# Combining two expert outputs on three engines, in one block with the second modulation

### What is the reference?

```python
# layer 0, second half: each token has 2 of 8 experts, with gates mult
x = x + gb * _L0_ffn_ref(h, ...)          # y = g0 * expert_a(h) + g1 * expert_b(h), then times gb of the batch
# layer 1, modulation
mod = (_silu(L1_c) @ L1_wmod).reshape(16, 6, 1, -1)
sa, ca, ga, sb, cb, gb = (mod[:, k] for k in range(6))
ga = (2 * (ga >= 0) - 1) * jnp.maximum(jnp.abs(ga), 0.25)      # gb likewise
h = _layernorm(x) * (1 + ca) + sa
```

### Which lines change?

The four steps of the combination are given to three engines: ScalarE multiplies the first row by its gate (Copy activation with a scale per partition), VectorE multiplies the second row by its gate and adds, GpSimd multiplies by gb, and VectorE adds into X, one batch later than the sum it belongs to. All 32 loads are issued by SyncE. The Fori loops are unrolled. The functions for this are handed to `modulation`, which places them among its own instructions: on ScalarE batches 0 to 2 ahead of Silu, 3 to 9 behind the modT copies, and 10 to 15 behind the gaB copies; on VectorE batches 0 to 3 ahead of the eight linked operations and the rest behind them. One block and one semaphore release with barrier fall away. gaB and gbN are allocated earlier, and the ring of one-hot tiles in the routing stage is 6 deep instead of 8.

```diff
-        def modulation(tag, c_in, w_in, first, gates, gb_rows=None):
+        def modulation(tag, c_in, w_in, first, gates, gb_rows=None, loads=None, scaled=None, sums=None, gated=None):
...
                 def _(sp):
...
+                    if loads is not None:
+                        loads(sp)
...
                 def _(pool):
...
                     pool.memset(rstd[:, 0:1], 0.0).then_inc(s_cst, 1)
+                    if gated is not None:
+                        gated(pool)

                 def _(act):
+                    if scaled is not None:
+                        scaled(act, 0, 3)
                     act.wait_ge(s_in, 16 * 2)
                     act.activation(sT[:, :], cT[:, :], ACT.Silu).then_inc(s_silu, 1)
...
                         act.activation(modT[:, n, :], bank[2][:, 32 * n:32 * n + B], ACT.Copy,
                                        bias=1.0 if n % 2 == 0 else 0.0).then_inc(s_cp, 1)
+                    if scaled is not None:
+                        scaled(act, 3, 10)
...
                             act.activation(gates[g][1][:, 4 * q:4 * q + 4, :].rearrange("p b d -> p (b d)"),
                                            bank[3 + n % 2], ACT.Copy).then_inc(s_out, 1)
+                    if scaled is not None:
+                        scaled(act, 10, B)

                 def _(dve):
                     ch = Chain(dve, s_dve, 8)
+                    if sums is not None:
+                        sums(dve, 0, 4)
...
                         nc.vector.tensor_copy(gb_rows[:, :], modN[:, GB * D:(GB + 1) * D])
+                    if sums is not None:
+                        sums(dve, 4, B)
...
-                OH = 8
+                OH = 6
...
+                def loads(sp):
+                    for b in range(B):
+                        par = b % RING
+                        if b >= RING:
+                            sp.wait_ge(s_use, b - RING + 1)
+                        for k in range(2):
+                            sp.dma_start(yg[:, par, k * NT:(k + 1) * NT, :], pairs[:, k * ALL + b * NT:k * ALL + (b + 1) * NT, :])\
+                                .then_inc(s_g[2 * par + k], 16)
+
+                def scaled(act, lo, hi):
+                    for b in range(lo, hi):
+                        par = b % RING
+                        act.wait_ge(s_g[2 * par], 16 * (b // RING + 1))
+                        if b >= RING:
+                            act.wait_ge(s_sum, b - RING + 1)
+                        for i in range(NT):
+                            last = act.activation(acc[:, par, i, :], yg[:, par, i, :], ACT.Copy,
+                                                  scale=gates[:, 0, b * NT + i:b * NT + i + 1])
+                        last.then_inc(s_one, 1)
+
+                def sums(dve, lo, hi):
+                    def residual(b):
+                        dve.wait_ge(s_gb, b + 1)
+                        xb = X[:, b * NT:(b + 1) * NT, :]
+                        nc.vector.tensor_tensor(xb, xb, acc[:, b % RING, :, :], ALU.add).then_inc(s_sum, 1)
+
+                    for b in range(lo, hi):
+                        par = b % RING
+                        dve.wait_ge(s_one, b + 1)
+                        dve.wait_ge(s_g[2 * par + 1], 16 * (b // RING + 1))
+                        for i in range(NT):
+                            last = nc.vector.scalar_tensor_tensor(out=acc[:, par, i, :], in0=yg[:, par, NT + i, :],
+                                                                  scalar=gates[:, 1, b * NT + i:b * NT + i + 1],
+                                                                  in1=acc[:, par, i, :], op0=ALU.mult, op1=ALU.add)
+                        last.then_inc(s_use, 1)
+                        if b:
+                            residual(b - 1)
+                    if hi == B:
+                        residual(B - 1)
+
+                def gated(pool):
+                    for b in range(B):
+                        a = acc[:, b % RING, :, :]
+                        pool.wait_ge(s_use, b + 1)
+                        pool.tensor_tensor(a, a, gbB[:, b:b + 1, :].broadcast_to([P, NT, D]), ALU.mult).then_inc(s_gb, 1)
+
+                modulation("m1", I["c1"], I["wmod1"], False, [(GA, gaB)], gbN, loads, scaled, sums, gated)

         release()
-        gaB = sb(ctx, "gaB", [P, B, D])
-        gbN = sb(ctx, "gbN", [B, D])
-        modulation("m1", I["c1"], I["wmod1"], False, [(GA, gaB)], gbN)
```

More of the change, by code:

```diff
@@ L695, in adaln_two_layers @@
         gbB = sb(ctx, "gbB", [P, B, D])
+        gaB = sb(ctx, "gaB", [P, B, D])
+        gbN = sb(ctx, "gbN", [B, D])
         identb = sb(ctx, "identb", [P, P], BF16)
@@ L1257, in adaln_two_layers @@
                 acc = sb(work, "acc", [P, RING, NT, D])
-                s_use, s_add = (sem(f"c0_{n}") for n in ("use", "add"))
+                s_one, s_use, s_gb, s_sum = (sem(f"c0_{n}") for n in ("one", "use", "gb", "sum"))
                 s_g = [sem(f"c0_g{n}") for n in range(2 * RING)]
-                LINKS = 3
                 pairs = ffn0[DUMP:DUMP + 2 * B * S, :].rearrange("(n p) d -> p n d", p=P)
[L1263 to L1308, removed]
```

### What did one profiled run look like?

The page is one execution under the profiler, slowest core; times in us unless marked ns, Lnnn a source line. Parts: engine busy times, 40 slices in busy tenths (PEclk is TensorE's granted clock), DMA queues, the critical chain, the costliest instruction groups (busy, mean ns, idle before and its releaser), DMA issues. The chain is left out here.

```text
span 3713.6 us, 76513 instructions
## 1 busy us (share of the span) xinstructions
PE 3164.8 (85%) x23839; PEld 2511.1 (68%) x23840; DVE 2612.8 (70%) x7259; ACT 2022.7 (54%) x4933; POOL 1414.4 (38%) x1776
## 2 busy tenths in 40 slices
PE   5999999999999963999981688888888889548998
PEld 3777777677777753699970477777777777547777
DVE  4898888989888856733336678877877877552444
ACT  3666666666666622155540567667666667213443
POOL 1111111111111111277761566666666667214430
PEclk9999999999999965999995899999999989657999
DMA  3000000000000002011113000000000000011111
GB/s 84 1 1 0 0 0 0 0 0 0 0 0 0 1 12 93 14 47 47 46 53 89 1 2 2 1 2 2 1 2 2 1 2 2 29 69 32 39 38 29
DMA packets 75265, 69.39 MB, mean 19 GB/s; under 512 B 17681, under 2 KB 66961, under 8 KB 74401
## 3 DMA queue, kind: packets, MB, share of 16 engines
q1 hardware_dynamic: 53744, 35.79, 3.3%
q0 software_dynamic: 12832, 26.31, 2.6%
q10 hardware_dynamic: 8448, 4.20, 0.4%
HBM read 44.76 MB, written 21.50 MB: 18 GB/s over the span
## 5 line engine op out<-in xcount | busy, mean ns | idle before, releaser
L529 ACT ACTIVATE PN<-duo,nmax 128x512 f32<-128x512 f32 (+3 forms) x1024 | 526.5, 526 | 370.7 <-DVE nmax L415 366.5
L1574 DVE TENSOR_SCALAR PT<-duo 128x384 int32<-128x384 int32 (+1 forms) x768 | 413.5, 593 | 224.8 <-PE duo L1763 217.9
L498 POOL TENSOR_TENSOR RB<-rec,one 128x256 f32<-128x256 f32 x256 | 156.7, 612 | 1089.3 <-DVE rec L423 1089.3
L415 DVE CUSTOM_DVE_ANT_0 duo<-duo,maskW 128x512 f32<-128x512 f32 (+3 forms) x1024 | 470.2, 520 | 32.9 <-PE duo L594 32.7
L1651 ACT ACTIVATE PT<-PT 128x384 f32<-128x384 f32 (+1 forms) x768 | 374.3, 558 | 152.3 <-DVE PT L1574 152.3
L593 PE MATMUL duo<-KH,QS 128*128 128x256 f32 (+2 forms) x1024 | 372.1, 374 | 5.1 <-ACT PN L529 1.7
L614 PE MATMUL duo<-ident,PN 128*128 128x128 f32 x2560 | 360.7, 279 | 12.8 <-DVE PT L436 11.6
L614 PEld LDWEIGHTS duo<-ident,PN 128*128 128x128 f32 x2560 | 277.9, 141 | 92.5 <-DVE PT L436 55.6
L627 PE MATMUL duo<-PT,V 128*64 128x512 f32 (+3 forms) x2048 | 332.0, 445 | 0.2
L436 DVE COPY PT<-duo 128x512 f32<-128x512 f32 x384 | 261.1, 680 | 88.5 <-PE duo L614 83.2
L1472 POOL TENSOR_TENSOR PT<-PT,Dg 128x256 f32<-128x256 f32 x256 | 196.5, 768 | 326.9 <-ACT PT L1651 322.1
(11 more groups left out here) (375 smaller groups left out, 7942.5 us busy)
## 6 DMA issues: line engine op xcount, KB each, us to landing
rows<-hn_h SPq DMA_DIRECT2D x32, 256.0 KB, 2.3
W<-in_w SPq DMA_DIRECT2D x3, 1792.0 KB, 13.0
X<-in_x SPq DMA_DIRECT2D x16, 256.0 KB, 5.5
yg<-ffn SPq DMA_DIRECT2D x16, 256.0 KB, 3.7
yg<-ffn ACTq DMA_DIRECT2D x16, 256.0 KB, 4.1
Y<-in_w SPq DMA_DIRECT2D x2, 2048.0 KB, 10.0
out<-X SPq DMA_DIRECT2D x16, 256.0 KB, 2.3
hg<-rows,idx POOLq DMA_INDIRECT x136, 2.6
```

Of the source, the lines that this page charges most:

```text
L415: ins = nc.vector.tensor_tensor_reduce(out=tile, in0=tile, in1=maskW[:, (NT - 1 - i) * P:S], scale=-1.0, scalar=-MASKED, op0=ALU.add, op1= ...
L529: ins = act.activation(PN[:, h % 4, pc:pc + (i + 1) * P], bank[(3 * h + k) % SRING][:, c:c + (i + 1) * P], ACT.Exp, bias=nmax[:, h % 2, i: ...
L1574: nc.vector.tensor_scalar(PT[:, h % PRING, c:c + w].bitcast(I32), bank[(3 * h + k) % SRING][:, m:m + w].bitcast(I32), 0x7FFFFFFF, None, AL ...
```

### How long did it take before?

| what | value |
|---|---|
| median of 3 runs | 3715.48 us (3710.27 to 3718.64) |
| profiled execution, and its span | 3715.29 us, span 3713.6 us |
| busy share of the span: PE, DVE, ACT, POOL | 85%, 70%, 54%, 38% |
| the experts' last output scatter issued | 1935.3 us |
| combination block: first DMA issue, first arithmetic, end of arithmetic | 1944.3, 1948.3, 2012.8 us |
| of one batch in it: DVE tensor_scalar x4, scalar_tensor_tensor x4, tensor_tensor, tensor_tensor | 0.88, 1.14, 0.69, 0.69 us, start to start 3.97 us |
| 256 KB loads in it, issue to landing (median, SyncE's and ScalarE's) | 3.7 and 4.1 us |
| modulation block: first instruction, Silu, end of the last modT copy of the four, last gaB copy ends | 2014.1, 2017.6, 2023.3, 2032.2 us |
| in it, on VectorE: eight linked operations and the copy of gb | 2021.9 to 2024.4 us |
| in it, on TensorE: 32 broadcast matmuls for gaB | 7.2 us from 2024.3, four copies of 0.60 us behind them |
| attention block: first instruction of VectorE | 2032.5 us |
| 16 loads of X at the start of the kernel, 256 KB each, all on SyncE's queue | issued from 1.73 us over 13.03 us; the next block starts at 19.56 us, once all have landed |

### What was expected?

VectorE's work in the combination was taken as the bound, at about 1.95 us a batch with the modulation in the same block; the next layer norm would come at 1993 us, so 3715.5 - 39 = 3676 us, range 3668 to 3688.

### What happened to the run time?

The kernel now needs 0.89% less time.

| kernel | median us | lowest to highest | runs |
|---|---|---|---|
| before | 3714.52 | 3710.27 to 3718.64 | 4 |
| changed | 3681.86 | 3679.24 to 3683.09 | 4 |

The ratio is 0.9911, with a 95% interval of 0.9894 to 0.9928: 32.7 us less. The profiled execution has a span of 3680.8 us against 3713.6 us.

The account below looks back on a forecast made before the run.

Parts of the forecast that it names:

- VectorE's time for a batch: Combination: VectorE keeps scalar_tensor_tensor (1.14 us) and the add into X (0.69 us), about 1.9 to 1.95 us with semaphores.
- All of the stretch lies on the path: First expert-row load to next block's first layer norm: 88.2 us in which nothing else runs, all on the path.
- the 18.2 us given for Silu to the last gate copy: Modulation chain after the combination: claimed to follow with 18.2 us from block to block.
- The other engines stay under that: Combination, per batch: ScalarE 1.1 us and GpSimd's 128x512 multiply about 1.2 us, both below VectorE's 1.9 to 1.95 us.
- ScalarE at most 0.28 us for each activation: Combination: four ScalarE activations a batch, each at most 0.28 us, 1.1 us together.
- The loads, 1.9 us per 512 KB, are near: Expert-row loads: 512 KB take 1.9 us, near VectorE's batch time; four batches of ring cover a 4 to 5 us landing.
- the 15.5 us behind it: Kernel's start: 16 loads of X moved 4.2 MB in some 15.5 us, the basis of the load estimate.
- The schedule: Merged block: rows 1949, Silu 1954, VectorE through batch 3 1963, linked operations 1965.5, combination's end 1992, layer norm 1993 us.
- The 1 to 2 us foreseen for ScalarE's batch 10 behind the gaB copies: Merged block: the gaB copies were to delay ScalarE's batch 10 by 1 to 2 us.
- Unrolling should cost nothing: Combination's loops and 6-deep one-hot ring: unrolling and the shallower ring were expected to cost nothing.
- The strongest way to the other side: Combination: GpSimd and VectorE slow each other, batch over 4.5 us, block 95 us, kernel 3723 us; chance of slower 0.02.

### Why was the prediction right or wrong?

The change shortened one stretch of the kernel, from the first DMA issue of the block that holds the combination to the next block's first layer norm, from 88.2 to 56.2 us, and the kernel from 3714.5 to 3681.9 us; predicted were 48.7 us for the stretch and 3676 us (3668 to 3688). Direction and range held, but VectorE's time for a batch, on which the sum rests, did not: GpSimd's multiply was taken as free and costs VectorE 1.0 us a batch. The range was wide enough to hold the 7.5 us by which the stretch was missed, and the reasoning gets no support from that. The kernels measured, each of which does only a part of the change or alters one thing in it:

| kernel | stretch us | median us |
|---|---|---|
| before | 88.2 | 3714.5 |
| VectorE's loop unrolled, nothing else | 79.7 | 3709.5 |
| unrolled, arithmetic spread over three engines, all loads by SyncE, two blocks | 68.1 | 3693.7 |
| unrolled, one block, all loads by SyncE, arithmetic on VectorE | 65.1 | 3697.6 |
| all of it: the change | 56.2 | 3681.9 |
| the change, gb multiplied on VectorE and not on GpSimd | 50.7 | 3681.6 |
| the change, GpSimd multiplying one column in 128 | 46.2 | 3673.8 |

The main cause of the gain is the modulation hidden under the combination (14.6 us, 79.7 to 65.1) together with the arithmetic taken off VectorE (11.6 us, 79.7 to 68.1); unrolling gives 8.5 us in this measure. The two larger figures include the move of ScalarE's loads to SyncE, which was not tried by itself. In the kernels' own times unrolling gives 6.6 us (ratio 0.9985, 0.9976 to 0.9995). Merging and spreading together give 23.5 us and not 26.2; one thing that only the two together bring is seen in the trace, VectorE's wait of 3.8 us for ScalarE's batch 3, which stands behind the modulation's copies. The 2.7 us were not divided further. The rest of the kernel took the same time in the profiles before and after (1681.2 and 1681.1 us).

Point by point:

- **All of the stretch lies on the path.** Right: the stretch is 32.0 us shorter and the span 32.8 us. Two sums are slightly off: the stretch from 88.2 to 48.7 us is 39.5 us and not 39, and the 18.2 us given for Silu to the last gate copy are those of the whole modulation block; from Silu (2017.6 us) to the end of the last copy (2032.2 us) it is 14.6 us.
- **VectorE keeps four scalar_tensor_tensor (its group, 1.14 us) and the add into X (0.69 us) of a batch, 1.9 to 1.95 us with semaphores.** This step failed. As far as it concerns VectorE alone it was even too high, because the rows of neighbouring operations overlap at their ends by about 0.1 us: with GpSimd's multiply cut to one column a batch took 1.64 us. In the changed kernel it took 2.66 us.
- **The other engines stay under that and so cost nothing.** This is the premise behind the failure. GpSimd's multiply is short enough (1.26 us alone), but it does not run beside VectorE's operations with both inputs in SBUF: in steady batches it was recorded for 1.65 us beside an add of 0.68 us and a group of scalar_tensor_tensor that took 2.13 instead of 1.14 us. With one column multiplied, the group took 1.13 us, while ScalarE's writes and the loads went on, so these are not to blame. With the group's second input, ScalarE's product, moved to PSUM it took 1.11 us in the middle of GpSimd's work; then the add into X was held instead (1.76 us). The Trainium skill states this in "SBUF — State Buffer", section "Who interferes with whom": a VectorE instruction with two SBUF inputs contends with a GpSimd instruction that reads SBUF, and the loser waits for the whole instruction. In these two runs and in the changed kernel's trace, measurement and page agree: in the changed kernel the first operation of a held group took 1.35 us, where its median is 0.34 us, and it ended 0.15 us after the multiply.
- **ScalarE at most 0.28 us for each activation.** Off: 0.39 us, 1.28 us a batch in place of 1.1. The 0.28 us were those of an activation out of PSUM with no scale per partition. It did not bind in steady batches.
- **The loads, 1.9 us per 512 KB, are near.** About right, though the 15.5 us behind it stand in no row; they lie between the 13.0 us of issuing the X loads and the 17.8 us to the next block. With the combination spread in a block of its own, ScalarE waited for the loads of its batches 1 to 6, and these started 1.74 to 1.81 us apart. The loads never bound VectorE in steady batches: at 1.64 us a batch it was ScalarE alone that waited for them, ahead of VectorE, which had itself lost 4.2 and 3.8 us behind ScalarE's modulation work. By these figures, an estimate, the loads would be the next limit.
- **The schedule.** Up to the eight linked operations it held: Silu 10.2 us after the stretch's start (forecast 9.7), VectorE through batch 3's group and the add behind it after 18.5 us (18.7). The eight linked operations and the copy of gb took 3.5 instead of 2.5 us, the first of them held by GpSimd for 1.07 us. The twelve batches and the tail took 33.1 us (1965.32 to 1998.43) where 26.5 were forecast. These 6.6 us and the 1.0 us of the linked operations are the miss of the stretch, 7.5 us. The 1 to 2 us foreseen for ScalarE's batch 10 behind the gaB copies were not lost here, as VectorE came there late; with GpSimd's multiply cut to one column it waited 3.8 us at that place.
- **Unrolling should cost nothing.** It gained: 3.54 us a batch instead of 3.97 with the old arithmetic. The sum had this gain without naming it, as it set the old 3.97 us against new operations counted almost bare; that part of the forecast gain came by luck.
- **The strongest way to the other side**, GpSimd and VectorE slowing each other on shared operands, came near the mechanism and mis-sized it: 2.66 us a batch and not over 4.5. Shared operands are not what decides: the group was held or free as its second input lay in SBUF or PSUM. Its own sum gives 3722 us (88.2 to 95), not 3723.

That GpSimd's share is better done by VectorE is shown for the stretch (2.25 against 2.66 us a batch, 50.7 against 56.2 us). For the whole kernel it stays open: the medians, taken at different times, are 3681.6 and 3681.9 us, and what follows the stretch varied between 1678.9 and 1684.0 us over the eight traces.

### What carries over to other kernels?

Before giving part of an elementwise chain to GpSimd, ask how many SBUF inputs VectorE's own operations have in that stretch: if two (and for some operations with one, see below), price GpSimd's operation as time on VectorE (here 1.0 us for what VectorE does in 0.6 us), and look for the wait in the lengths of rows, not in the idle column. ScalarE took its share (0.87 us of VectorE's batch) with no such price: with ScalarE at work and GpSimd nearly idle VectorE's group kept its 1.13 us. The chain of small dependent steps on several engines was cheap to hide inside a block in which one engine works alone (14.6 us of the stretch), as long as the helper engine's turns are ordered so that the busy engine does not run out of input in between (here it did, for 3.8 us).

### What did the runs show of the hardware?

- VectorE operations that wait for one another by a semaphore (linked), in a loop whose waits and addresses come from registers stood 0.14 to 0.16 us apart, the same operations unrolled 0.03 to 0.04 us; with the turns of the loop, 0.5 us a batch (first start to last start over 15 batches: 60.75 against 53.03 us).
- A one-input tensor_scalar of only 16x128 was held as well, 1.28 instead of 0.21 us. The same section of "SBUF — State Buffer" in the Trainium skill counts tensor_scalar among the operations that can enter a mode with both ports, given the right operands, and then contend; the trace agrees, as the same operation took 0.21 us with GpSimd's multiply cut to one column.
- Who comes first is not always the same: at 1966.52 us in the changed kernel two multiplies, recorded for 3.92 us together, started with one that took 2.70 us, while VectorE's add and group ran undisturbed (0.67 and 1.12 us), with the same 0.15 us between the starts of add and multiply as in the batches where the group was held. Why it went the other way there was not found out.
